# A blocked linear-recurrence mixer: C operands stored by chunk, state outputs in two groups inside the products

### What is the reference?

```python
gate, value_raw, params = split(einsum('btd,od->bto', x, W_in))
value = silu(conv(value_raw))
bc = einsum('bti,oi->bto', value, W_bc).reshape(B, T, H, 4, N)
bc = bc / (sqrt(sum(bc * bc, -1)) + EPS)
Bz, Bx, Cz, Cx = bc[..., 0, :], bc[..., 1, :], bc[..., 2, :], bc[..., 3, :]
def step(carry, inp):
    z, s = carry
    ...
    S = 1.0 / (1.0 + dt * k + dt * dt * A)
    z = S * (z - dtE * A * s + dtE * (Bz * u))
    s = s + dtE * z + dtE * (Bx * u)
    y = einsum('bhn,bhnd->bhd', Cz, z) + einsum('bhn,bhnd->bhd', Cx, s)
    return (z, s), y
y = (scan(step) + skip * value) * silu(gate)
x = x + einsum('bti,oi->bto', y, W_out)
```

### What does the change do?

C is stored chunk by chunk (g, c, l) instead of with the chunk as the fastest index. VectorE writes the two scaled products of C into T0 and T1 (parts of AB), and GpSimd adds them with the second parts and writes C in the new order. `outputs_state` and `spread_states` take a first chunk and do four chunks each: the first group of states is spread ahead of `rows_out` and multiplied right behind `outputs_local`, ahead of `products(b, 1)`; the second is spread after two units and multiplied amid the products, behind `own_values`. `gated` goes to hook 14 of the recursion; the other hooks come two steps earlier. `projection` goes ahead of `value`, `scale(b, 2)` and `scale(b, 3)` go behind it, and `residual` goes behind the T products of the first half. The same sums are computed.

```diff
--- before.py
+++ after.py
@@ -138,7 +138,7 @@
         ET = E[:, :, :, :].rearrange("p k h (a l) -> p k (h a) l", l=L)
 
         GM = [E[:, 0, gh].rearrange("p (a l) -> p a l", l=L) for gh in range(2)]
-        C_rows = C[:, :, :, :].rearrange("p k h (g l c) -> p k (h g) c l", l=L, c=CH)
+        C_rows = C[:, :, :, :].rearrange("p k h (g c l) -> p k (h g) c l", l=L, c=CH)
         T0, T1 = (AB[:, 0].rearrange("p l a -> p (l a)")[:, HU * i:HU * i + HU] for i in range(2))
         VD = E[:, 1, 1, 0:HU // 2]
 
@@ -557,13 +557,10 @@
                         mm = pe.matmul(out_rows(g, c), ub[:, gc, :], GM[gc // HG][:, gc % HG, :], start=(c == 0 and g < 4), stop=False)
                 mm.then_inc(local_mm, 1)
 
-            def outputs_state(b, between={}):
-
-                for c in range(CH):
-                    if c in between:
-                        between[c]()
-                    if c % 4 == 0:
-                        pe.wait_ge(vb_ready, 8 * b + c + 5)
+            def outputs_state(b, first):
+
+                pe.wait_ge(vb_ready, 8 * b + first + 5)
+                for c in range(first, first + 4):
                     for g in range(G):
                         pe.matmul(out_rows(g, c), vb[:, c % 4, 0, g, :], C_rows[:, 0, g, c, :], start=False, stop=False)
                         mm = pe.matmul(out_rows(g, c), vb[:, c % 4, 1, g, :], C_rows[:, 1, g, c, :], start=False,
@@ -580,6 +577,11 @@
                 mm.then_inc(out_mm, 1)
 
             def first_half(b, before):
+
+                def between_products():
+                    own_values(b)
+                    if before:
+                        outputs_state(b - 1, 4)
 
                 if before:
                     gate(b - 1)
@@ -590,23 +592,21 @@
                 dt_inner(b)
                 if before:
                     outputs_local(b - 1)
-                products(b, 1, {4: lambda: own_values(b)})
+                    outputs_state(b - 1, 0)
+                products(b, 1, {4: between_products})
                 scale(b, 0)
                 scale(b, 1)
-                if before:
-                    outputs_state(b - 1, {6: lambda: scale(b, 2)})
-                else:
-                    scale(b, 2)
-                scale(b, 3)
 
             def second_half(b, before, after):
 
-                if after:
-                    value(b + 1)
                 if before:
                     projection(b - 1)
                 if after:
+                    value(b + 1)
+                scale(b, 2)
+                if after:
                     d_rows(b + 1)
+                scale(b, 3)
                 scale(b, 4)
                 chunk_inputs(b, 0)
                 scale(b, 5)
@@ -673,7 +673,8 @@
             scores(last, 1)
             outputs_local(last)
             turn_tiles(0, EARLY)
-            outputs_state(last)
+            outputs_state(last, 0)
+            outputs_state(last, 4)
             outer_products()
             projection(last)
 
@@ -810,29 +811,30 @@
                 act.activation(kin[:, :, :, 4 * gh:4 * gh + 4, :].rearrange("p c k g d -> p c k (g d)"),
                                ps[:, 6, :].rearrange("p (c k m) -> p c k m", c=CH, k=2), ACT.Copy).then_inc(kin_ready, 1)
 
-            def spread_states(b):
-                for c in (0, 4):
-                    act.wait_ge(st_ready, 18 * b + 2 * c + 9)
-                    if c or not isinstance(b, int) or b:
-                        act.wait_ge(y_mm, 8 * b + c)
-                    for j in range(4):
-                        rows = slice(32 * j, 32 * j + 32)
-                        act.activation(vb[rows, :, :, :, DH * j:DH * j + DH].rearrange("p c k g d -> p (c k g) d"),
-                                       hist[rows, c:c + 4].rearrange("p c k g d -> p (c k g) d"),
-                                       ACT.Copy).then_inc(vb_ready, 1)
+            def spread_states(b, c):
+                act.wait_ge(st_ready, 18 * b + 2 * c + 9)
+                if c or not isinstance(b, int) or b:
+                    act.wait_ge(y_mm, 8 * b + c)
+                for j in range(4):
+                    rows = slice(32 * j, 32 * j + 32)
+                    act.activation(vb[rows, :, :, :, DH * j:DH * j + DH].rearrange("p c k g d -> p (c k g) d"),
+                                   hist[rows, c:c + 4].rearrange("p c k g d -> p (c k g) d"),
+                                   ACT.Copy).then_inc(vb_ready, 1)
 
             def first_half(b, before):
                 if before:
                     gate(b - 1)
                     chunk_inputs(b - 1, 1)
-                rows_out(b, 1, 0, 4)
+                    spread_states(b - 1, 0)
+                rows_out(b, 1, 0, 2)
+                if before:
+                    spread_states(b - 1, 4)
+                rows_out(b, 1, 2, 4)
                 own_values(b)
                 rows_out(b, 1, 4, 7)
                 split_scales(b, 0)
                 rows_out(b, 1, 7, 8)
                 roots(b, 1)
-                if before:
-                    spread_states(b - 1)
 
             def second_half(b, after):
                 skipped(b)
@@ -885,7 +887,8 @@
             chunk_inputs(NB - 1, 1)
             act.wait_ge(ln2, 2 * EARLY + 1)
             act.activation(ln_rstd[:, 0:EARLY], ln_mv[:, 0:EARLY, 1], ACT.Sqrt).then_inc(root2, 1)
-            spread_states(NB - 1)
+            spread_states(NB - 1, 0)
+            spread_states(NB - 1, 4)
 
 
             act.wait_ge(ln2, LN_A + 5)
@@ -910,10 +913,11 @@
                 pool.wait_ge(ec, ec_of + 7)
                 pool.tensor_tensor(by_chunk_rows(raw[:, 1, gh]), over_time(E[:, 0, gh]), over_time(T1),
                                    ALU.subtract).then_inc(ec_pool, 1)
-                pool.wait_ge(ec, ec_of + 13)
-                pool.tensor_tensor(C[:, 0, gh], C[:, 0, gh], raw[:, 3, gh], ALU.add).then_inc(ec_pool, 1)
-                pool.wait_ge(ec, ec_of + 14)
-                pool.tensor_tensor(C[:, 1, gh], C[:, 1, gh], raw[:, 2, gh], ALU.add).then_inc(ec_pool, 1)
+                pool.wait_ge(y_mm, 8 * b)
+                for comp, part in enumerate((T0, T1)):
+                    pool.wait_ge(ec, ec_of + 13 + comp)
+                    pool.tensor_tensor(by_chunk_rows(C[:, comp, gh]), over_time(part), over_time(raw[:, 3 - comp, gh]),
+                                       ALU.add).then_inc(ec_pool, 1)
 
             def states(b):
 
@@ -1107,7 +1111,7 @@
                 step(slot(1), raw[:, 1, gh], slot(1))
                 dve.wait_ge(ec, n + 5)
                 if gh == 1:
-                    dve.wait_ge(ec_pool, EP * b + 2)
+                    dve.wait_ge(ec_pool, EP * b + 4)
                 step(over_time(T0), B, steps(Z[:, 0], gh, 1))
                 step(over_time(T1), B, steps(Z[:, 1], gh, 1))
                 after_t()
@@ -1122,9 +1126,9 @@
                 after_scale()
                 step(B, B, steps(pi, gh, 1))
                 dve.wait_ge(ec, n + 12)
-                dve.wait_ge(y_mm, 8 * b)
-                step(over_time(C[:, 0, gh]), B, steps(Z[:, 0], gh, 1))
-                step(over_time(C[:, 1, gh]), B, steps(Z[:, 1], gh, 1))
+                dve.wait_ge(ec_pool, EP * b + 4 * gh + 2)
+                step(over_time(T0), B, steps(Z[:, 0], gh, 1))
+                step(over_time(T1), B, steps(Z[:, 1], gh, 1))
 
             def turn_b(b, gh):
                 for comp in (1, 0):
@@ -1235,23 +1239,19 @@
 
                 def after_sheared():
                     if before:
-                        gated(b - 1)
+                        residual(b - 1)
                     row_scales(b, 1)
 
-                def after_scaled():
-                    if before:
-                        residual(b - 1)
-                    turn_b(b, 0)
-
-                hooks = {8: turn_values, 10: lambda b: row_scales(b, 0)}
+                hooks = {6: turn_values, 8: lambda b: row_scales(b, 0)}
                 if before:
-                    hooks[5] = lambda b: mask_scores(b - 1, 1)
+                    hooks[3] = lambda b: mask_scores(b - 1, 1)
+                    hooks[14] = lambda b: gated(b - 1)
                 coefficients(b)
                 recursion(b, hooks)
                 dve.wait_ge(rec_a, REC * b + REC)
                 if after:
                     dve.memset(d_rows_of[:, :, 0], 0.0).then_inc(zero_col, 1)
-                operands(b, 0, after_t=after_sheared, after_scale=after_scaled)
+                operands(b, 0, after_t=after_sheared, after_scale=lambda: turn_b(b, 0))
                 operands(b, 1, after_e=(lambda: running_products(b + 1)) if after else (lambda: None),
                          after_t=lambda: mask_scores(b, 0))
                 turn_b(b, 1)
```

### What did one profiled run look like?

One profiled execution on the slowest core, in us unless ns is written; L12 is line 12 of the kernel. 1 busy time (PEld: TensorE's weight loads), 2 busy tenths in 40 slices (PEclk: granted clock), 3 DMA queues, 4 the chain that ended last, 5 costly groups with the idle time before them and its releaser, 6 DMA issues.

```text
span 1112.5 us, 38769 instructions
## 1 busy us (share of the span) xinstructions
PE 775.6 (70%) x16816; PEld 595.7 (54%) x16816; DVE 790.0 (71%) x1702; ACT 464.3 (42%) x627; POOL 314.7 (28%) x501
## 2 busy tenths in 40 slices
PE   2357668676858577777858577776858667765488
PEld 2245456555646464656646464655646555644466
DVE  3729988589748887489738878389748878586731
ACT  1265355163724545154524535064623536160222
POOL 2000232522331232522341232521331232523510
PEclk9689768688868968688868958598778869786569
DMA  5112102020112002020102002020111102001001
GB/s 172 44 52 83 43 3 81 6 78 8 40 46 61 25 4 83 8 75 7 58 29 66 20 3 83 5 77 7 40 46 49 37 4 77 4 1 29 4 2 39
DMA packets 19112, 44.52 MB, mean 40 GB/s; under 512 B 3072, under 2 KB 9360, under 8 KB 18800
## 3 DMA queue, kind: packets, MB, share of 16 engines
q1 hardware_dynamic: 18928, 41.82, 12.1%
HBM read 39.13 MB, written 2.49 MB: 37 GB/s over the span
## 4 chain that ended last, share of the span: by engine, by line
PE 53%; DVE 18%; issue 15%; ACT 8%; ACTq 0%; DVEq 0%
PE ps L455 21%; PE ps L544 13%; PE ps L438 5%; DVE ps L1091 5%; ACT vb L820 3%; PE ps L568 2%; DVE E L1136 2%; DVE E L1132 2%; PE ps L557 2%; PE ps L569 1%; PE ps L521 1%; DVE rt L1068 1%; PE ps L699 1%; PE ps L477 1%; PE ps L513 1%
## 5 line engine op out<-in xcount | busy, mean ns | idle before, releaser
L455 PE MATMUL ps<-V,w_ring 128*128 128x256 f32 x1024 | 270.3, 418 | 28.5 <-ACT raw L773 23.4
L455 PEld LDWEIGHTS ps<-V,w_ring 128*128 128x128 f32 x1024 | 206.0, 209 | 86.2 <-ACT raw L773 27.0
L544 PE MATMUL ps<-C,raw 32*32 32x32 f32 x8192 | 140.1, 235 | 94.2 <-issue 80.4
L772 ACT ACTIVATE sq<-ps 128x512 f32<-128x512 f32 x128 | 76.5, 598 | 290.8 <-PE ps L455 290.6
L544 PEld LDWEIGHTS ps<-C,raw 32*32 32x32 f32 x8192 | 129.4, 143 | 110.3 <-issue 110.3
L1136 DVE TENSOR_TENSOR E<-ps,causal 128x1024 f32<-128x1024 f32 x16 | 19.6, 1225 | 171.0 <-PE ps L544 171.0
L1051 DVE TENSOR_TENSOR ZS<-ZS,rec_t 128x128 f32<-128x128 f32 x512 | 126.0, 286 | 0.1
L1047 DVE TENSOR_TENSOR rec_t<-AB,ZS 128x128 f32<-128x128 f32 x512 | 125.3, 286 | 0.5
L914 POOL TENSOR_TENSOR C<-C,raw 128x1024 f32<-128x1024 f32 x16 | 37.9, 2372 | 195.9 <-DVE C L1091 195.9
L1091 DVE TENSOR_TENSOR ps<-raw,ps 128x1024 f32<-128x1024 f32 x64 | 78.1, 1221 | 6.0 <-PE ps L477 5.6
L949 POOL TENSOR_TENSOR to_end<-ZS,pi 128x128 f32<-128x128 f32 x8 | 3.7, 456 | 269.4 <-DVE ZS L1051 269.4
(11 more groups left out here) (160 smaller groups left out, 1428.6 us busy)
## 6 DMA issues: line engine op xcount, KB each, us to landing
w_ring<-in_w_bc SPq DMA_DIRECT2D x64, 512.0 KB, 3.5
x_scratch<-raw SPq DMA_DIRECT2D x1, 1024.0 KB, 3.9
xt<-in_x SPq DMA_DIRECT2D x8, 128.0 KB, 2.1
out_y<-C SPq DMA_DIRECT2D x4, 256.0 KB, 2.3
x<-x_scratch SPq DMA_DIRECT2D x7, 128.0 KB, 3.4
coef<-in_sel SPq DMA_DIRECT2D x1, 512.0 KB, 5.4
w_conv<-in_conv_w SPq DMA_DIRECT2D x1, 512.0 KB, 4.5
w_ring<-in_w SPq DMA_DIRECT2D x2, 256.0 KB, 3.0
```

What stands on the lines that cost most here:

```text
L455: mm = pe.matmul(ps[:, 6 + u % 2, TB * i:TB * i + TB], weights[:, half, P * g4:P * g4 + P], V[:, half, :], start=(half == 0), stop=(half = ...
L544: mm = pe.matmul(ps[rows, 4 + bank, L * m:L * m + L], EF[comp][rows, gc, :], C_rows[rows, comp, gc // CH, gc % CH, :], start=(comp == 0), ...
L772: act.activation(sq[:, u % 3, :], ps[:, 6 + u % 2, :], ACT.Square).then_inc(sq_ready, 1)
```

### How long did it take before?

| | |
|---|---|
| time, median of 3 runs | 1126.29 us (1118.97 to 1130.08) |
| profiled execution: its time, span | 1114.26 us, 1112.5 us |
| busy: TensorE, its weight loads, VectorE, ScalarE, GpSimd | 70%, 54%, 71%, 42%, 28% |
| mean granted TensorE clock | 0.786 of full |
| chain that ended last: PE, DVE, issue, ACT | 53%, 18%, 15%, 8% |
| `scores` matmuls, L544 (8192 records) | 140.1 us busy |
| state-part matmuls, L568 (1024 records; L569 as many) | 34.1 us busy |
| `spread_states`, L820 (64) | 40.2 us busy, 34.5 us idle before |

### What was expected?

The prediction took a chain of VectorE and TensorE, one after the other, as the bound: 5.4 - 4.7 = +0.7 us in each of 7 blocks, some 5 us slower, mostly offset by the clock; 1127 us, within 1112 to 1140.

### Faster or slower?

The edit cost 2.2% of the run time.

Four runs of the changed kernel took 1149.86 us in the median (1143.13 to 1154.45), four of the kernel before 1125.84 us (1118.97 to 1130.08): a ratio of 1.0215, 95% interval 1.0142 to 1.0287, so some 24 us slower. The profiled executions have spans of 1141.3 and 1112.5 us (1143.13 and 1114.26 us as times), each under the median of its kernel. Forecast were 1127 us, within 1112 to 1140.

A forecast was written before the change was run, and what follows sets the result against it.

The forecast's parts named there:

- The gain of 4.7 us a block on VectorE: Operand part on VectorE: the 3.33 us wait for state outputs and 0.69 + 0.69 us of gating leave, 4.7 us a block.
- The 5.4 us that TensorE pays: State outputs before and amid the products, ahead of the scales: 4 us of matmuls plus a gap of some 1.4 us.
- one gap of 1.4 us: TensorE, first group of state outputs right behind scores and local outputs: one stall of small matmuls, some 1.4 us.
- VectorE is not ahead either: Recursion behind the mask: two more steps (some 3.2 us) and gating; operands begin 4.7 to 5.4 us later by both engines.
- Storing C by chunk should not shorten the scores: Score matmuls on TensorE: no gain expected from contiguous C, as their gaps are not in the reading of operands.
- the sum ends where the operand part ends: Block sum taken only up to VectorE's operands: 5.4 - 4.7 = +0.7 us, with no term for later stretches.
- +0.7 us a block: Net of TensorE's 5.4 us and VectorE's 4.7 us in each of 7 blocks, some 5 us slower.
- The clock, which was to give most of it back: TensorE: denser matmuls before the products may lift the clock earlier and return most of the some 5 us.

### Why was the prediction wrong?

**The main cause.** The new order of the work makes the kernel slower, not the new layout: with the order alone and C stored as before it took 1.0216 of the kernel before (1.0143 to 1.0288), with the layout alone 0.9992 (0.9956 to 1.0028), and the change has 1.0215. The order puts 256 small matmul records (the state outputs) into the stretch between the mask and the operands (VectorE's scaling of B and C), where TensorE is what ends last. The operands begin 6.05 us later in each block (32.16 for 26.11 us after the mask), and the shorter VectorE part gives 4.58 us back. That is +1.5 us. Two losses behind it make it 4.2 us a block: the first scores take 15.49 us for 13.52 (+1.97), and the row scales (small VectorE operations behind the first operands) run against GpSimd's sums (+0.72). These shares are read from the traces; no run put the two groups of state outputs back behind the first scales with the rest of the new order kept.

**The gain of 4.7 us a block on VectorE: right.** The wait of 3.3 us for the state outputs and 1.4 us of gating should leave the operand part; it shortened by 4.58 us, with the residual, which moved in, taken off.

**The 5.4 us that TensorE pays: right in kind, a little small.** Forecast were 2 us for each group and one gap of 1.4 us. Measured were 6.05 us: 3.3 us of work on both groups (the second, amid the products, took 1.3 us) and 2.5 us of idle time more, with 1.5 to 1.8 us of stop in the first group and 0.6 to 0.9 us behind the second. The forecast expected one gap and read no cause for it; the runs point to code that comes late. With three quarters of one group's records left out, the stop came back in the next group, 2.1 to 3.0 us long, and the operands began no sooner. The Trainium skill, page "Runtime: NRT & Kernel Launch", section "Instruction fetch mechanics", says that code comes in 16 KiB blocks of 256 instructions, fetched while the current block runs, and that the cost is mostly hidden. The blocks are those of this trace (128 matmuls and 128 weight loads, 16384 bytes each), but the cost is not hidden here: in the changed kernel's scores 128 records ran for 1.93 us and TensorE then stood for up to 2.1 us.

**"VectorE is not ahead either": without effect.** The forecast let the recursion delay the operands by as much as TensorE, since two more of its steps and the gating now lie behind the mask. It does end later, 29.5 us after the mask for 25.0. But with the recursion's other work put back two steps later it ended 3.2 us sooner, the operands began no sooner, and the time stayed within the noise (1.0256, 1.0170 to 1.0343): TensorE alone set the start.

**"Storing C by chunk should not shorten the scores": right, though the read is quicker.** 128 records went from 2.12 to 1.93 us, and the stops between them took it back: with the layout alone the kernel had 0.9992 of the time.

**The step that failed: that the sum ends where the operand part ends.** The forecast booked +0.7 us a block and took all that follows as unchanged. Measured were +4.2 us. Of the 3.5 us between them 0.65 are the TensorE term above and 0.12 the gain on VectorE; 2.7 are two terms that it put at nothing.

- The first scores, +1.97 us: the larger one. They stop after 97 records for about 2 us, and the next code transfer starts only 1.0 us into them; where the stop is missing, one had started 2 to 3 us ahead of them. The stop came in all six blocks of the changed kernel and of the order alone, and in 2 of 6 of the kernel before, where the two blocks with it took 15.25 us and the four without 12.66: four blocks more with the stop are worth 1.7 of the 1.97 us. It goes with the small matmuls ahead of the scores (`chunk_inputs`, which make the states' inputs). In the new order they no longer wait for a late ScalarE copy of the next block's decay rows (`d_copies`) and start 7.0 us ahead of the scores, where it was 5.4 in most blocks. Held back by one VectorE operation, they started 6.1 us ahead, 3 of 6 blocks lost the stop, and the scores of these took 12.1 to 13.6 us. The time of that kernel showed no gain (1.0237, 1.0156 to 1.0318), so this cause is shown in the traces and not in the time. What makes a transfer start early or late was not settled; in the kernel before it went either way with the same start of 5.4 us.
- The row scales, +0.72 us. The tensor_scalar on `rt` took 1.21 us for 0.28, in every block, ending with GpSimd's sum; a copy behind it took 0.47 for 0.28. The two together are +1.12, less 0.41 for the residual, which now stands ahead of this stretch. With only the spreading moved ahead the same instruction took 2.45 us. The Trainium skill, page "SBUF — State Buffer", section "SBUF: two separate sides", says that VectorE in its fast modes and GpSimd take one shared port pair in turns, each for a whole instruction; by that rule an instruction that starts amid a sum waits for its end, and the trace agrees (end at 644.50, sum's end at 644.36 us).

**The clock, which was to give most of it back, did not.** The forecast hoped that denser matmuls ahead of the products would lift it earlier. The mean granted clock fell from 0.786 to 0.762. The first 24 product records took 6.59 us in the mean of six blocks, for 6.69 before; they took 5.45 us in two blocks and 6.7 to 8.2 in the others. With the order alone they took 5.45 us in all six, so an early lift was there in that kernel and in a third of the blocks of the changed one; what decides it is open. Most of the fall lies behind the operands, at 0.77 for 0.89 up to the first scores, where VectorE is what ends last; the first scores themselves had 0.50 for 0.54, with four of the six blocks before at 0.50 too. In the kernel with three quarters of a group left out, eight product records behind a stop of 2.98 us took 3.05 us for 1.92.

**The wait itself was a cheap place.** With only the spreading moved ahead, VectorE's wait fell from 3.3 to 0.27 us, and the kernel had 0.9971 of the time before (0.9939 to 1.0002). The 3.0 us a block that were won came back: 2.2 us as the longer tensor_scalar, the rest, in three of six blocks, as a chain through the matmuls and ScalarE copies of the next block's decay rows. That wait had covered GpSimd's sums and this chain.

### What carries over to other kernels?

Before moving matmuls out of an engine's wait, ask which engine ends last in the place they go to: 256 small records cost 6.05 us a block there, and the wait and the gating that left VectorE's part were worth 4.58. For runs of small matmuls count code as well as columns; in this kernel leaving out three quarters of one group moved its stop into the next. Follow the sum on past the stretch that was changed: more than half of this loss lay behind it. A wait is also shelter for other engines: when it closes, look at what ran in it (here GpSimd's sums, against which the next VectorE instruction then ran for 1.21 us in place of 0.28).

### What did the runs show of the hardware?

- Small matmuls (32x32 fp32) in a long run took 1.93 to 2.15 us for 128 records and then mostly stopped, for 0.5 to 2.6 us; the code transfers amid the scores started 3.3 to 4.4 us apart (3.56 to 3.74 us in the mean of each kernel), whether the operand C was read with a step of 8 elements or contiguously.
- With the step, 128 records took 2.12 us at a granted clock of 0.50 and of 1.00 alike. Contiguous they took 1.93 us at 0.50, and 225 records took 2.08 us at 1.00; behind these the stop was 2.30 us, so the quicker read gave nothing.
- The second group of state outputs, amid products at a granted clock of 1.00, took 1.28 us for 128 records with C contiguous and 2.03 us with the step.
- The same program had first scores of 12.3 us in one block and 15.3 us in another of the kernel before, by whether a code transfer had started 2 to 3 us ahead of them.
- A VectorE tensor_scalar of 64x256 fp32 in SBUF took 0.28 us alone and up to 2.45 us while GpSimd added; the reciprocal beside it stayed at 1.75 us.
